# A three-layer graph network on one core: another store order, a re-divided front part, and node operations set apart in the third loop

### What does this kernel compute?

```python
h = relu(layernorm(x))
neigh = segment_sum(h[src], dst) / max(degree, 1)
x = x + h @ W_self.T + b_self + neigh @ W_neigh.T        # first layer: mean over neighbours
h = relu(layernorm(x))
def gat(x, W, al, ar, b):                                # 4 heads of 64
    z = x @ W
    el, er = sum(z * al), sum(z * ar)                    # per node and head
    e = leaky_relu(el[src] + er[dst], 0.2)
    ex = exp(e - segment_max(e, dst)[dst])
    out = segment_sum(z[src] * ex / segment_sum(ex, dst)[dst], dst)
    return elu(out + x + b)
x = x + gat(gat(h, W0, al0, ar0, b0), W1, al1, ar1, b1)
```

### What was edited?

The edge lists are loaded as 96 rows and one row, in place of 97 rows. The accumulator is cleared by four quarters, two on ScalarE and two on VectorE, between the node halves 9 to 12, in place of one GpSimd memset. In the first loop the `hin` and `z` stores of a node pair are issued by SyncE right after the `x1` move of that same pair, instead of after the chunk loads of the next turn. In the third loop `attend` and the end of `elu_out` are split into `divide`, `residual` and `with_x1`, each placed between steps of the chunk's attention chain; the second loop keeps them together. `divide` has a wait for `rescaled`, which the last of the chunk before has set.

```diff
-                pool.wait_ge(s_pen, 16 * HEADS)
-                pool.memset(accf, 0.0).then_inc(s_xz, 1)
...
-                    sp.dma_start(d_i[0:whole, 1:CE + 1], dst[0:whole * CE].rearrange("(c e) -> c e", e=CE)).then_inc(s_eload, 16)
+                    sp.dma_start(d_i[0:EVEN, 1:CE + 1], dst[0:EVEN * CE].rearrange("(c e) -> c e", e=CE)).then_inc(s_eload, 16)
+                    sp.dma_start(d_i[EVEN:whole, 1:CE + 1], dst[EVEN * CE:whole * CE]
+                                 .rearrange("(c e) -> c e", e=CE)).then_inc(s_eload, 16)
...
+                def cleared(part):
+                    nc.scalar.activation(accf[:, part * CUT:(part + 1) * CUT], zero_c[:, 0:1].broadcast_to([P, CUT]),
+                                         ACT.Copy).then_inc(s_xz, 1)
...
+                    if i in (10, 12):
...
+                        cleared((i - 10) // 2)
...
+                        V.memset(accf[:, 2 * CUT:3 * CUT], 0.0).then_inc(s_xz, 1)
+                    if i == 12:
+                        V.memset(accf[:, 3 * CUT:], 0.0).then_inc(s_xz, 1)
...
-            def attend(dve, n, tiles):
+            def divide(dve, n, tiles, tail=False):
                 V = nc.vector
+                if not tail:
+                    dve.wait_ge(s["rescaled"], n + 1)
+                    dve.sem_inc(dve_turn, 1)
...
+            def residual(dve, n):
...
+            def with_x1(dve, n):
...
-                        def node_moves(n, first=False, last=False):
-                            if first:
-                                tiles = slot_tiles(sp, 0, 2 * PAIRS)
-                            else:
-                                tiles = slot_tiles(sp, PAIRS * n - PAIRS, (2 if last else 3) * PAIRS)
-                                h_z_store(sp, n - 1, tiles[0:PAIRS])
-                                tiles = tiles[PAIRS:]
+                        def node_moves(n, last=False):
+                            tiles = slot_tiles(sp, PAIRS * n, (1 if last else 2) * PAIRS)
                             x1_store(sp, n, tiles[0:PAIRS])
                             sp.wait_ge(s["node_xout"], 16 * PAIRS * n + 16 * PAIRS)
                             if not last:
                                 x1_load(sp, tiles[PAIRS:])
+                            h_z_store(sp, n, tiles[0:PAIRS])
...
                                 if not start:
                                     elu_out(dve, g.n + (c - 1))
-                                attend(dve, n, slot_tiles(dve, PAIRS * n, PAIRS))
+                                if mid:
+                                    attend(dve, n, slot_tiles(dve, PAIRS * n, PAIRS))
                             if more:
                                 pack_el(g1, c1)
                             add(g, c, 0, base[0], first)
+                            if final and not start:
+                                with_x1(dve, g.n + (c - 1))
                             if more:
                                 local_maxima(g1, c1)
+                            if final:
+                                divide(dve, n, slot_tiles(dve, PAIRS * n, PAIRS))
                             if ahead:
                                 er_windows(*step(g, c, 2), ga.n + c)
                             if more:
                                 carries(slot(c1), n + 1)
                             add(g, c, 1, base[1], first)
+                            if final:
+                                residual(dve, n)
                             if more:
                                 exponents(c1, n + 1)
```

More of the change, by code:

```diff
@@ L317, in gnn_kernel @@
         WLOADS = 7 + 4 * HEADS
+        EVEN = whole // 16 * 16
+        CUT = ACC_TILES // 4 * AW
         EDGE_STEPS = 8
@@ L363, in _ @@
                 pool.tensor_copy(lanes[:, :], lane_i).then_inc(s_ident, 1)
-                pool.wait_ge(s_ev, EDGE_STEPS + 2)
-                pool.wait_ge(s_eT, 2 * CT + 1)
-                pool.wait_ge(s_estore, 48)
-                pool.wait_ge(s_pen, 16 * HEADS)
-                pool.memset(accf, 0.0).then_inc(s_xz, 1)
             @block.sync
@@ L392, in edge_loads @@
                         sp.dma_start(d_most, dst[EDGES - 1:EDGES].unsqueeze(0).broadcast_to([NCH, 1])).then_inc(s_eload, 16)
-                    sp.dma_start(d_i[0:whole, 1:CE + 1], dst[0:whole * CE].rearrange("(c e) -> c e", e=CE)).then_inc(s_eload, 16)
+                    sp.dma_start(d_i[0:EVEN, 1:CE + 1], dst[0:EVEN * CE].rearrange("(c e) -> c e", e=CE)).then_inc(s_eload, 16)
+                    sp.dma_start(d_i[EVEN:whole, 1:CE + 1], dst[EVEN * CE:whole * CE]
+                                 .rearrange("(c e) -> c e", e=CE)).then_inc(s_eload, 16)
                     sp.dma_start(d_i[whole:whole + 1, 0:rest + 1],
                                  dst[whole * CE - 1:EDGES].unsqueeze(0)).then_inc(s_eload, 16)
-                    sp.dma_start(s_i[0:whole, :], src[0:whole * CE].rearrange("(c e) -> c e", e=CE)).then_inc(s_eload, 16)
+                    sp.dma_start(s_i[0:EVEN, :], src[0:EVEN * CE].rearrange("(c e) -> c e", e=CE)).then_inc(s_eload, 16)
+                    sp.dma_start(s_i[EVEN:whole, :], src[EVEN * CE:whole * CE]
+                                 .rearrange("(c e) -> c e", e=CE)).then_inc(s_eload, 16)
                     sp.dma_start(s_i[whole:whole + 1, 0:rest], src[whole * CE:EDGES].unsqueeze(0)).then_inc(s_eload, 16)
@@ L451, in _ @@
                         between[i]()
-                sp.wait_ge(s_xz, 1)
+                sp.wait_ge(s_xz, 4)
                 for tab in (x1_tab, hin_tab):
@@ L462, in _ @@
                 act.wait_ge(s_masks, 2)
+                def cleared(part):
+                    nc.scalar.activation(accf[:, part * CUT:(part + 1) * CUT], zero_c[:, 0:1].broadcast_to([P, CUT]),
+                                         ACT.Copy).then_inc(s_xz, 1)
                 for i in range(HALVES):
                     t0 = i % 2 * HALF
+                    if i in (10, 12):
+                        if i == 10:
+                            act.wait_ge(s_eT, 2 * CT + 1)
+                            act.wait_ge(s_ev, EDGE_STEPS + 2)
+                            act.wait_ge(s_estore, 48)
+                            act.wait_ge(s_pen, 16 * HEADS)
+                        cleared((i - 10) // 2)
                     act.wait_ge(s_agg, HALF * i + HALF)
@@ L544, in _ @@
                                       sq.rearrange("p (h t) -> p h t", h=HEADS)[:, :, 0])
-                dve.wait_ge(s_eload, 112)
+                dve.wait_ge(s_eload, 144)
                 step = [0]
@@ L667, in _ @@
                 for i in range(8, HALVES):
+                    if i == 10:
+                        dve.wait_ge(s_eT, 2 * CT + 1)
+                        dve.wait_ge(s_ev, EDGE_STEPS + 2)
+                        dve.wait_ge(s_estore, 48)
+                        dve.wait_ge(s_pen, 16 * HEADS)
+                        V.memset(accf[:, 2 * CUT:3 * CUT], 0.0).then_inc(s_xz, 1)
+                    if i == 12:
+                        V.memset(accf[:, 3 * CUT:], 0.0).then_inc(s_xz, 1)
                     half_stats(i)
@@ L959, in attend @@
                                     .broadcast_to([P, HEADS, HD]), ALU.mult).then_inc(s["fin_div"], 1)
+            def residual(dve, n):
+                V = nc.vector
                 dve.wait_ge(s["fin_hin"], 16 * PAIRS * n + 16 * PAIRS)
@@ L967, in attend @@
                 V.tensor_tensor(node_a, node_a, node_in[:, :, :], ALU.add).then_inc(s["fin_a"], 1)
+            def attend(dve, n, tiles, tail=False):
+                V = nc.vector
+                divide(dve, n, tiles, tail)
+                residual(dve, n)
                 if mid:
@@ L985, in elu_out @@
                                        op0=ALU.add, op1=ALU.max).then_inc(s["fin_out" if mid else "fin_elu"], 1)
-                if mid:
-                    return
+            def with_x1(dve, n):
+                V = nc.vector
                 dve.wait_ge(s["fin_elu"], n + 1)
@@ L1078, in _ @@
                             if not gat and c >= SLOTS:
-                                node_moves(c - SLOTS, first=(c == SLOTS))
+                                node_moves(c - SLOTS)
                             if gat and c >= 2:
@@ L1107, in _ @@
                                 node_moves(n, last=(n + 1 == NCH))
-                            h_z_store(sp, NCH - 1, slot_tiles(sp, PAIRS * (NCH - 1), PAIRS))
                             node_stored(sp, NCH)
@@ L1685, in _ @@
                             elu_out(dve, NCH - 1)
+                        if final:
+                            with_x1(dve, NCH - 1)
                         if not gat:
@@ L1754, in _ @@
                         for i in range(2):
-                            attend(dve, i, [DONE - 1 + i + m for m in range(PAIRS)])
+                            attend(dve, i, [DONE - 1 + i + m for m in range(PAIRS)], tail=True)
                             elu_out(dve, i)
+                            with_x1(dve, i)
                 return
```

(2 more changed lines are left out.)

### What does the profiler show before the change?

One profiled execution on the slowest core, in us unless ns is written; L12 is line 12 of the kernel. 1 busy time (PEld: TensorE's weight loads), 2 busy tenths in 40 slices (PEclk: granted clock), 3 DMA queues, 4 the chain that ended last, 5 costly groups with the idle time before them and its releaser, 6 DMA issues. The chain is left out here.

```text
span 6684.5 us, 118960 instructions
## 1 busy us (share of the span) xinstructions
PE 4921.5 (74%) x24993; PEld 3856.0 (58%) x24993; DVE 4272.9 (64%) x12481; ACT 3860.7 (58%) x10736; POOL 4579.6 (69%) x4731
## 2 busy tenths in 40 slices
PE   1366666666666666888888888886888888888886
PEld 0255555555555555666666666664666666666664
DVE  4333343333333345888788878874888888888887
ACT  1444444444444435777777777764666666666664
POOL 1477666666666646777777777773777777777774
PEclk9977887778777787999999999997999999999998
DMA  4555555555555544555555555553555555555554
GB/s 144 158 170 162 157 155 158 154 151 153 154 158 156 153 123 115 151 149 149 151 150 149 149 151 150 149 148 87 147 145 144 145 147 147 147 145 146 146 145 113
DMA packets 657343, 980.53 MB, mean 147 GB/s; under 512 B 174523, under 2 KB 505914, under 8 KB 656444
## 3 DMA queue, kind: packets, MB, share of 16 engines
q0 software_dynamic: 225792, 629.71, 35.0%
q1 hardware_dynamic: 431238, 347.99, 16.5%
HBM read 788.14 MB, written 189.07 MB: 146 GB/s over the span
## 5 line engine op out<-in xcount | busy, mean ns | idle before, releaser
L1131 POOL DMA_INDIRECT slots<-z_tab,rec x3136 | 3048.8, 972 | 965.2 <-issue 932.1
L1304 PE MATMUL pair<-slots,onehot 128*128 128x260 f32 (+1 forms) x9408 | 2633.2, 422 | 156.8 <-DMA slots<-h_tab,rec 121.9
L1304 PEld LDWEIGHTS pair<-slots,onehot 128*128 128x128 f32 x9408 | 1842.6, 206 | 515.6 <-issue 247.5
L1164 ACT ACTIVATE onehot<-lanes,rec 128x128 f32<-128x128 f32 x4704 | 1495.1, 389 | 1046.6 <-PE pair L1304 1034.6
L1131 POOL DMA_INDIRECT slots<-h_tab,rec x1568 | 1505.2, 960 | 702.2 <-issue 443.1
L1488 DVE SCALAR_TENSOR_TENSOR acc<-pair,rec,acc 128x260 f32 (+1 forms) x2352 | 1030.6, 478 | 953.8 <-PE pair L1304 888.7
L1595 DVE TENSOR_TENSOR slots<-slots,ps_w 128x1040 f32<-128x1040 f32 x784 | 941.5, 1222 | 84.7 <-PE ps_w L1381 72.2
L1352 PE MATMUL ps_x<-w_self_neigh,er_x 128*64 128x128 f32 x6272 | 840.7, 284 | 87.8 <-ACT w_self_neigh L1176 87.4
L1167 ACT ACTIVATE onehot<-onehot,one_c 128x512 f32<-128x512 f32 x1176 | 848.7, 722 | 38.2
L1352 PEld LDWEIGHTS ps_x<-w_self_neigh,er_x 128*64 128x64 f32 x6272 | 695.2, 141 | 207.3 <-ACT w_self_neigh L1176 165.9
L827 PE MATMUL pair<-ident,er_x 128*128 128x128 f32 x396 | 109.7, 432 | 757.3 <-ACT er_x L786 757.3
(11 more groups left out here) (222 smaller groups left out, 5649.4 us busy)
## 6 DMA issues: line engine op xcount, KB each, us to landing
z_tab<-node_z SPq DMA_DIRECT2D x396, 132.0 KB
node_in<-hin_tab SPq DMA_DIRECT2D x398, 128.0 KB
slots<-z_tab,rec POOLq DMA_INDIRECT x3136
node_lhs<-x_tab SPq DMA_DIRECT2D x200, 128.0 KB
out<-wz SPq DMA_DIRECT2D x199, 128.0 KB
node_in<-x_tab SPq DMA_DIRECT2D x198, 128.0 KB
x_tab<-node_in SPq DMA_DIRECT2D x198, 128.0 KB, 2.3
hin_tab<-er_x SPq DMA_DIRECT2D x198, 128.0 KB
```

What stands on the lines that cost most here:

```text
L1131: pool.indirect_dma_start(slots[:, k, t, 0:width], None, table, bass.IndirectOffsetOnAxis(ap=rec[:, c, t:t + 1], axis=0),).then_inc(s["row ...
L1164: nc.scalar.activation(onehot[:, b, t, :], lanes[:, :], ACT.Abs, bias=rec_f[:, c, col:col + 1]).then_inc(s["wz0"], 1)
L1304: last = T.matmul(banks[(QUADS * c + q) % BANKS][:, 0:cols_in], onehot[:, b, t, :], slots[:, k, q * QT + t, 0:cols_in], start=(t == 0), st ...
```

### How fast was the old version?

| what | value |
|---|---|
| median of 3 runs | 6689.53 us (6681.51 to 6690.01) |
| the profiled execution's own time | 6686.42 us |
| its span | 6684.5 us |
| PE busy | 4921.5 us (74%) |
| DVE busy | 4272.9 us (64%) |
| ACT busy | 3860.7 us (58%) |
| POOL busy | 4579.6 us (69%) |
| gathers on POOL (3136 from the z tables, 1568 from h0) | 3048.8 and 1505.2 us busy; idle just before them 965.2 and 702.2 us |

### What did the forecast say?

The prediction took GpSimd's gathers to limit the first and third loops. It summed 215 (first loop), 50 (front) and 10 (third loop) to 275 us off 6689.5, about 6415 us, range 6345 to 6510 us.

### Faster or slower?

The kernel now needs 1.6% more time.

The changed kernel takes 6785.74 us (median of 4 runs, 6775.34 to 6817.25) against 6687.83 us before: the ratio is 1.0156, with a 95% interval of 1.0121 to 1.0191. It is slower by 98 us, where 275 us less were forecast. Two stages did gain, and the third loop lost more than both.

The account below looks back on a forecast made before the run.

Parts of the forecast that it names:

- First loop: First loop: earlier stores end norm_relu's wait, GpSimd's gathers then limit at 20.2 us a chunk; 2.2 us each, about 215 us less.
- Front: Front, before the first loop: even edge-list load and moved memset, less two clears, counted as 50 us less.
- The wait for the edge lists: Front: VectorE idles 61.65 us for the source list; an even load should return some 40 us.
- the cast: Front: small VectorE cast lasting 21.46 us beside the GpSimd memset; moving the memset should return some 20 us.
- the two VectorE clears: Front: two quarter clears moved to VectorE, expected to cost about 11 us together, estimated from the memset's 21.77 us.
- the transfers of x: Front: transfers of x and h0 may bind later, so only 50 us was counted for the front.
- Third loop: Third loop: GpSimd already full at 20.6 us for 16 gathers; moved VectorE work cannot speed them, 10 us less.
- The way to a slower kernel that the prediction named: Third loop: later residual delays ELU and attention until VectorE sets the pace; 3.5 us more a chunk, about 6750 us; slower 0.03.

### Why was the prediction wrong?

The forecast was 275 us less, and the changed kernel took 98 us more. The main cause is the third loop's new order of VectorE's node operations, by which that loop lost 434 us: with that order alone put back the kernel took 6350.5 us, a ratio of 0.9472 to the kernel before instead of 1.0156.

- **First loop, forecast 215 us less: right, a little small.** The reasoning was that the late `hin` and `z` stores held `norm_relu`, and that the gathers would set the pace at 20.2 us a chunk. Measured are no wait of `norm_relu` for the stores (499.1 us before), 20.1 us a chunk, and 259 us less from the loop's first gather to the next loop's. About 30 us of the 259 are the loop's drain, from its last gather to the next loop's first (102.7 to 73.0 us), which the sum left out.
- **Front, forecast 50 us less: right, too small.** It gained 75.0 us. The wait for the edge lists gave back 54 us (61.65 to 7.29) where 40 were counted; the cast gave back 21 us as forecast, and the two VectorE clears took 5.47 us each, also as forecast. The front did not come to hang on the transfers of x, as the prediction feared: VectorE's waits for them fell from 20.8 to 7.6 us. For both stages this is read from their waits and durations; no run undid one of these changes alone.
- **Third loop, forecast 10 us less: this step failed.** The prediction said that GpSimd was full, with 20.6 us for a chunk's 16 gathers, so that moving VectorE work into its waits could not speed the gathers, and counted 10 us. The first half is right. The mistake was to conclude that the loop would stay bound by GpSimd: the loop had a second chain, through VectorE, TensorE, ScalarE and SyncE, that nearly filled the same 20.6 us, and its slack was not worked out. About 2 us of `divide` put into that chain cost 1.4 us a chunk (135 us in 98), so by this estimate the chain had well under 1 us to spare. A chunk became 25.1 us, and the loop took 434 us more.
- **The way to a slower kernel that the prediction named** was the late residual delaying ScalarE's ELU and the attention chain until VectorE sets the pace, at 3.5 us a chunk with about 6750 us for the kernel. A late residual that delays ELU is what happened, at 4.4 us a chunk (434.1 / 98) and 6785.7 us in all, but by another path: through the out store in SyncE's stream, with `divide` as a second cause, and with VectorE not setting the pace, since it waited 469.3 us for TensorE's sums in 1800 us. That the size came near is in part luck. The path was given a chance of 3%, though it could have been worked out from the order of SyncE's stream: the wait for the residual (`fin_a`) stands ahead of the `hin` loads and these ahead of the out store, on which ELU's first step (`elu_exp`) waits.

What the runs put in its place is two causes in one chain. First, the out store. SyncE issues it behind its wait for the residual, so a late residual makes a late store, and ScalarE's `elu_exp` waits for its landing (2.3 us a chunk); its copies of the transposed one-hot matrices stand behind that, and TensorE waits for those. With only the store issued ahead of that wait the kernel took 6472.6 us (0.9648). With VectorE's order put back and only the store and loads held back, it took 6553.8 us (0.9771), against 6350.5 us. Second, `divide`, which takes about 2 us of VectorE's time with the idle gap before it (0.6 us), stands ahead of the carries that TensorE's next quad waits for. With the store ahead and `divide` back at the head of the chunk the kernel took 6328.4 us (0.9463), and GpSimd's wait on TensorE was nearly gone (6.7 us in 1300). The other moved operations were harmless: with the addition of x1 alone apart it took 6345.2 us.

What stays open is how much of the 434 us is the TensorE clock. Its granted mean was 0.84 of full speed in the slow third loop and 0.93 before (between the levels of 1.2 and 2.4 GHz), and TensorE's products with the destinations' scores took 351 ns in the mean instead of 282 ns; 32 of them in a chunk make 2.2 us, an estimate of the most that these products can have added to the chain. The clock went with the waits: from 4700 to 6000 us it was 0.87 with only the store and loads held back, 0.90 with only the store issued ahead, and 0.92 to 0.93 in the three runs that lost nothing. Its share in lengthening the chain was not separated. That the two causes cost more together (449 us) than alone (206 us, with a slightly longer wait for the store, and 129 us) is measured; that `divide` delays the residual and so the store is read from the order and the timeline. No run left the residual alone in its late place with SyncE's order as changed.

### What carries over to other kernels?

An engine with idle time has room only where it is idle while nobody waits for it: at the head of this loop's chunk VectorE's node work ran beside TensorE's sums, and a few microseconds later the same work stood ahead of what TensorE needed. When an operation is moved later, follow every semaphore that it signals through the other engines' program order, the queue that issues the DMAs included; a store that stands behind a wait on one operation is delayed with it, and so is whoever must wait for that store. If one engine sets the pace, work out how much the next chain lacks to the same period before calling a change on it free.

### What did the runs show of the hardware?

A load of 97 rows of 8 KB ran on very little of the DMA hardware. In the kernel before, from the start to 110 us in 40 slices (busy tenths of the 16 engines, then GB/s):

```profile
DMA  2999800000000000000303150003710699500899
GB/s 63 326 358 349 242 12 27 27 27 27 27 27 27 27 27 27 26 27 27 110 31 109 37 186 27 27 27 98 82 13 1 188 346 304 169 0 0 257 239 385
```

The edge lists went at 27 GB/s, while the loads of 128-partition tiles just before ran at up to 358 GB/s. As 96 rows and one row, VectorE's wait for them fell from 61.65 to 7.29 us. The Trainium skill, page "DMA: Bandwidth & Descriptors", section "Why a DMA increments its semaphore by 16 and not by 1", says that a DMA is split over the largest number of engines up to 16 that divides the slowest dimension of both its sides, which for 97 rows is one. The trace fits that, with its 27 GB/s and under a tenth of the 16 engines' time busy, but it does not show the number of engines.

A VectorE cast of 392 columns took 21.46 us beside a 21.77 us memset on GpSimd, ended with it, and took 0.36 us once the memset was elsewhere. The Trainium skill, page "SBUF — State Buffer", section "Who interferes with whom", says that a VectorE cast in a two-port mode and a GpSimd instruction exclude each other for the whole instruction. The pair of durations fits that; the trace does not show the mode in which the cast ran. Clearing 6,500 columns took 5.47 us on VectorE and 5.60 us on ScalarE, against 21.77 us for four times as many on GpSimd: the memset's speed was not the loss, the blocked neighbour was.
